# A cross-attention and mixture-of-experts kernel: values projected ahead of the loop, and another order of a tile's work on TensorE

## The diff under test

The four value projections move ahead of the loop's first steps, where they take the place of filler matmuls, into two PSUM banks; ScalarE evicts and masks them after the first `top_T`, and VectorE writes only the column of ones (`lay_sums`). On TensorE a step now goes: key-row scores of tile i, query-row scores of tile i+1, output projection of tile i-3 (it was i-2, at the end), attention and transposes as before, and last the query projection of tile i+2. ScalarE takes the first two exponentials ahead of the second normalisation's, VectorE takes the maximum first in a step and adds the residual later in it, and its late constants move from tile 0 to tile 3. The mask's load is issued after the key loads, and TensorE waits for one more copy ahead of the first `gate_up`.

```diff
--- before.py
+++ after.py
@@ -210,7 +210,7 @@
         ld_query, ld_const, ld_keys, ld_values, ld_mask, ld_mask_k, ld_raw0, ld_pads = (sem(n) for n in ("ld_query", "ld_const", "ld_keys", "ld_values", "ld_mask", "ld_mask_k", "ld_raw0", "ld_pads"))
         dv_zero, st_zero, dv_link, pe_keys, pe_vals, dv_keys = (sem(n) for n in ("dv_zero", "st_zero", "dv_link", "pe_keys", "pe_vals", "dv_keys"))
         dv_vals, dv_minus, po_clear = (sem(n) for n in ("dv_vals", "dv_minus", "po_clear"))
-        dv_masked = sem("dv_masked")
+        dv_masked, dv_keep, ac_vals = sem("dv_masked"), sem("dv_keep"), sem("ac_vals")
         ld_xa, ld_xr = sems("ld_xa", UNROLL), sems("ld_xr", 2)
         st_x1, st_xn2, st_xT = sems("st_x1", 2), sems("st_xn2", 2), sems("st_xT", 2)
         dv_bn1, dv_ag1, dv_bn2, dv_ag2 = (sem(n) for n in ("dv_bn1", "dv_ag1", "dv_bn2", "dv_ag2"))
@@ -507,7 +507,7 @@
 
             def project_values(b):
                 for k, kp in ((0, P), (1, DC - P)):
-                    last = mm(ps[0:M, S0 + 2, 0:D], ctx_s[0:kp, k, cut(b * M, M)], wv_s[0:kp, k, :],
+                    last = mm(ps[0:M, S0 + 2 + b // 2, cut(b % 2 * D, D)], ctx_s[0:kp, k, cut(b * M, M)], wv_s[0:kp, k, :],
                               start=k == 0, stop=k == 1)
                 last.then_inc(pe_vals, 1)
 
@@ -567,6 +567,20 @@
                 return i
 
             def step(s, has, tile, batch):
+                if has(0):
+                    if tile(0) == 0:
+                        pe.wait_ge(ac_vals, B)
+                        pe.wait_ge(dv_vals, 1)
+                    if tile(0) == 0:
+                        pe.wait_ge(dv_minus, 1)
+                        pe.wait_ge(dv_masked, 2)
+                    if has(-1):
+                        pe.wait_ge(ac_exp, 4 * tile(-1) + 4)
+                    if has(-4):
+                        pe.wait_ge(dv_x1, tile(-4) + 1)
+                    score_T(batch(0), s % 2)
+                    pe.wait_ge(ac_top, tile(0) + 1)
+                    subtract_top()
                 if has(1):
                     pe.wait_ge(dv_qt, tile(1) + 1)
                     if tile(1) % (TILES // B) == 0:
@@ -579,20 +593,19 @@
                         pe.wait_ge(ac_top, tile(0) + 1)
                     score(batch(1), (s + 1) % 2)
                     if tile(1) == 0:
-                        fill_time(6)
-                if has(0):
-                    if tile(0) < B:
-                        pe.wait_ge(dv_vals, tile(0) + 1)
-                    if tile(0) == 0:
-                        pe.wait_ge(dv_minus, 1)
-                        pe.wait_ge(dv_masked, 2)
-                    if has(-1):
-                        pe.wait_ge(ac_exp, 4 * tile(-1) + 4)
-                    if has(-3):
-                        pe.wait_ge(dv_x1, tile(-3) + 1)
-                    score_T(batch(0), s % 2)
-                    pe.wait_ge(ac_top, tile(0) + 1)
-                    subtract_top()
+                        project_values(2)
+                        project_values(3)
+                if has(-3):
+                    pe.wait_ge(dv_ont, tile(-3) + 1)
+                    if tile(-3) == 0:
+                        pe.wait_ge(ld_const, 32)
+                    if has(0):
+                        pe.wait_ge(ac_exp, 4 * tile(0) + 1)
+                    elif has(-4):
+                        pe.wait_ge(dv_x1, tile(-4) + 1)
+                    for k in range(KT):
+                        last = mm(ps[:, banks(tile(0))[2], 0:D], attT[:, k, :], wo_s[:, k, :], start=k == 0, stop=k == KT - 1)
+                    last.then_inc(pe_wo, 1)
                 if has(-1):
                     if has(1):
                         pe.wait_ge(dv_max, 4 * tile(1) + 1)
@@ -647,24 +660,9 @@
                     pe.wait_ge(ac_rows, tile(2) + 1)
                     query()
                     if tile(2) == 0:
-                        fill_time(4)
-                if has(-2):
-                    pe.wait_ge(dv_ont, tile(-2) + 1)
-                    if tile(-2) == 0:
-                        pe.wait_ge(ld_const, 32)
-                    if has(0):
-                        pe.wait_ge(ac_exp, 4 * tile(0) + 1)
-                    elif has(-3):
-                        pe.wait_ge(dv_x1, tile(-3) + 1)
-                    for k in range(KT):
-                        last = mm(ps[:, banks(tile(0))[2], 0:D], attT[:, k, :], wo_s[:, k, :], start=k == 0, stop=k == KT - 1)
-                    last.then_inc(pe_wo, 1)
-                if has(1) and tile(1) < B:
-                    if tile(1) == 0:
                         pe.wait_ge(ld_values, 16)
-                    else:
-                        pe.wait_ge(ac_exp, 4 * tile(0) + 3)
-                    project_values(tile(1))
+                        project_values(0)
+                        project_values(1)
 
             phase_a(pe, step, -2, TILES, with_batch=True)
 
@@ -712,6 +710,7 @@
 
 
             pe.wait_ge(po_wlo, TILES)
+            pe.wait_ge(dv_ont, TILES - 1)
             gate_up(0, 0, (0,))
             peeled(step, TILES + 1, batch=True)
             gate_up(0, 0, (1,))
@@ -742,9 +741,9 @@
 
         @block.scalar
         def _(ac):
-            ac.dma_start(mask_s[:], mask.rearrange("b k -> (b k)").unsqueeze(0).partition_broadcast(P)).then_inc(ld_mask, 16)
             ac.dma_start(raw[:, cut(0, 2 * D)], ctx_w[:, cut(2 * B * M, 2 * D)]).then_inc(ld_keys, 16)
             ac.dma_start(context[:, 0:2 * B * M], ctx_w[:, 0:2 * B * M]).then_inc(ld_keys, 16)
+            ac.dma_start(mask_s[:], mask.rearrange("b k -> (b k)").unsqueeze(0).partition_broadcast(P)).then_inc(ld_mask, 16)
             ac.dma_start(mask_k[0:M, :], mask_t).then_inc(ld_mask_k, 16)
             ac.dma_start(context[:, 2 * B * M:], ctx_w[:, KEY_COLS:]).then_inc(ld_values, 16)
 
@@ -763,16 +762,16 @@
                     if has(0):
                         ac.wait_ge(pe_rows, tile(0) + 1)
                     normalise(xn[:, s % 2, :], xa[:, (s + 2) % UNROLL, :], mv1[:, s % 2, :]).then_inc(ac_xn, 1)
+                if has(0):
+                    ac.wait_ge(pe_st, tile(0) + 1)
+                    soften(0, s % 2)
+                    soften(1, s % 2)
                 if has(-LX):
                     ac.wait_ge(po_dev2, tile(-LX) + 1)
                     if has(-LX - 2):
                         ac.wait_ge(pe_rows, tile(-2) + 3)
                         ac.wait_ge(st_xn2[s % 2], uses(tile(-LX - 2), s % 2, 2) * 16)
                     normalise(xn2[:, s % 2, :], x1[:, s % 2, :], mv2[:, s % 2, :]).then_inc(ac_xn2, 1)
-                if has(0):
-                    ac.wait_ge(pe_st, tile(0) + 1)
-                    soften(0, s % 2)
-                    soften(1, s % 2)
                 if has(-1):
                     ac.wait_ge(pe_o, tile(-1) + 1)
                     copy(o_s[:].rearrange("p n t -> p (n t)"), ps[:, G0, :]).then_inc(ac_o, 1)
@@ -787,6 +786,13 @@
                 if has(1):
                     ac.wait_ge(pe_top, tile(1) + 1)
                     copy(top_T, ps[:, G0 + 3, 0:P]).then_inc(ac_top, 1)
+                    if tile(1) == 0:
+                        ac.wait_ge(po_clear, 1)
+                        ac.wait_ge(dv_keep, 1)
+                        for b in range(B):
+                            ac.wait_ge(pe_vals, b + 1)
+                            nc.scalar.activation(vals[0:M, b, :, 0:HD], ps[0:M, S0 + 2 + b // 2, cut(b % 2 * D, D)].rearrange("k (h c) -> k h c", h=H),
+                                                 ACT.Copy, scale=keep_v[0:M, b:b + 1]).then_inc(ac_vals, 1)
                 if has(0):
                     soften(2, s % 2)
                     soften(3, s % 2)
@@ -939,7 +945,7 @@
             def value_masks():
                 dv.wait_ge(ld_mask_k, 16)
                 link(V.tensor_copy(keep_k[0:M], mask_k[0:M]))
-                link(V.tensor_tensor(keep_v[0:M], keep_k[0:M], none[0:M], ALU.max))
+                V.tensor_tensor(keep_v[0:M], keep_k[0:M], none[0:M], ALU.max).then_inc(dv_keep, 1)
 
             def by_batch(ap, b, n):
                 return ap[:, :, cut(b * M, n * M)].rearrange("p k (b m) -> p k b m", m=M)
@@ -967,13 +973,11 @@
                     i = V.tensor_scalar(keys[:, cut(b, n), :, cut(e * M, M)].rearrange("p b k m -> p k b m"), by_batch(keys_m, b, n), parity[:, e:e + 1], None, ALU.mult)
                 i.then_inc(dv_keys, 1)
 
-            def lay_values(b):
-                if b == 0:
-                    dv.wait_ge(po_clear, 1)
-                dv.wait_ge(pe_vals, b + 1)
-                V.tensor_scalar(vals[0:M, b, :, 0:HD], ps[0:M, S0 + 2, 0:D].rearrange("k (h c) -> k h c", h=H),
-                                keep_v[0:M, b:b + 1], None, ALU.mult)
-                V.tensor_copy(vals[0:M, b, :, HD], keep_v[0:M, b:b + 1].to_broadcast([M, H])).then_inc(dv_vals, 1)
+            def lay_sums():
+
+                dv.wait_ge(po_clear, 1)
+                dv.wait_ge(dv_keep, 1)
```

(39 more changed lines are left out.)

## The computation

```python
def _L0_xattn_ref(x, context, context_mask, Wq, Wk, Wv, Wo):
    q = (x @ Wq).reshape(B, N, HEADS, hd).transpose(0, 2, 1, 3)
    k = (context @ Wk).reshape(B, M, HEADS, hd).transpose(0, 2, 1, 3)
    v = (context @ Wv).reshape(B, M, HEADS, hd).transpose(0, 2, 1, 3)
    scores = jnp.einsum('bhid,bhjd->bhij', q, k) * scale
    scores = jnp.where(context_mask[:, None, None, :], scores, max_neg)
    attn = jax.nn.softmax(scores, axis=-1)
    out = jnp.einsum('bhij,bhjd->bhid', attn, v)
    return out.transpose(0, 2, 1, 3).reshape(B, N, DIM) @ Wo
...
# _L0_ffn_ref: a shared SwiGLU expert (256 -> 1024 -> 256) for every token, and 2 of 7 routed ones,
# weighted by the two largest softmax probabilities of the router
x = x + _L0_xattn_ref(_layernorm(x), ctx_768, mask, Wq, Wk, Wv, Wo)
x = x + _L0_ffn_ref(_layernorm(x), ...)
```

## Where the time went without the edit

| what | value |
|---|---|
| time, median of 3 runs | 1193.41 us (1193.36 to 1198.24) |
| the profiled execution | 1193.05 us, its span 1191.3 us |
| busy: TensorE / VectorE / ScalarE / GpSimd | 1151.4 / 589.4 / 453.5 / 360.0 us |
| chain that ended last | TensorE 89%; line 705 (gate and up matmuls, 4992 of them) 47%, line 691 (down) 23% |
| TensorE busy, 40:220 us | 179.3 of 180 us |
| TensorE busy, 220:260 us | 33.9 of 40 us |

### Its profile

The page is one execution under the profiler, slowest core; times in us unless marked ns, Lnnn a source line. Parts: engine busy times, 40 slices in busy tenths (PEclk is TensorE's granted clock), DMA queues, the critical chain, the costliest instruction groups (busy, mean ns, idle before and its releaser), DMA issues.

```text
span 1191.3 us, 30084 instructions
## 1 busy us (share of the span) xinstructions
PE 1151.4 (97%) x11646; PEld 1109.6 (93%) x11647; DVE 589.4 (49%) x1294; ACT 453.5 (38%) x810; POOL 360.0 (30%) x473
## 2 busy tenths in 40 slices
PE   7999999989999999999999999999999999999995
PEld 5788888789999999998999999999999999999995
DVE  5777777548334333353436454544345346334342
ACT  2576666545232322342324343323233225223221
POOL 1244444300777000022332322223323323323222
PEclk8999999989999999999999999999999999999998
DMA  3433332342521111114213242412114112112111
GB/s 106 161 108 102 103 108 87 108 175 73 117 45 36 53 53 40 39 41 138 35 31 101 63 128 33 128 31 35 31 22 141 27 26 35 27 26 35 26 27 18
DMA packets 66729, 81.00 MB, mean 68 GB/s; under 512 B 18136, under 2 KB 60632, under 8 KB 65624
## 3 DMA queue, kind: packets, MB, share of 16 engines
q1 hardware_dynamic: 48976, 41.13, 12.0%
q0 software_dynamic: 16160, 19.22, 10.2%
q10 hardware_dynamic: 1528, 19.75, 4.3%
HBM read 53.26 MB, written 27.03 MB: 67 GB/s over the span
## 4 chain that ended last, share of the span: by engine, by line
PE 89%; DMA 4%; issue 2%; DVE 2%; ACT 1%; POOL 1%; POOLq 0%; ACTq 0%; SPq 0%; DVEq 0%
PE ps L705 47%; PE ps L691 23%; PE ps L531 3%; PE ps L554 3%; PE ps L547 2%; PE ps L660 2%; PE ps L566 2%; PE ps L523 2%; DMA out_rows<-arena,rows_s 2%; PE ps L677 1%; PE ps L637 1%; DMA arena<-xT_d 1%; PE ps L538 1%; DMA routes<-in_ctx_w 1%; DVE w_lo L1125 1%
## 5 line engine op out<-in xcount | busy, mean ns | idle before, releaser
L705 PE MATMUL ps<-xT_hi,w_hi 128*128 128x256 f32 x1664 | 473.0, 284 | 4.2 <-DVE arena L1085 2.9
L705 PE MATMUL ps<-xT_lo,w_hi 128*128 128x256 f32 x1664 | 472.3, 284 | 0.0
L705 PE MATMUL ps<-xT_hi,w_lo 128*128 128x256 f32 x1664 | 472.1, 284 | 0.0
L821 ACT ACTIVATE arena<-ps 128x512 f32<-128x512 f32 x208 | 124.1, 597 | 534.9 <-PE ps L705 534.9
L705 PEld LDWEIGHTS ps<-xT_hi,w_hi 128*128 128x128 f32 x1664 | 320.7, 193 | 4.7 <-issue 2.2
L705 PEld LDWEIGHTS ps<-xT_lo,w_hi 128*128 128x128 f32 x1664 | 320.8, 193 | 0.1
L705 PEld LDWEIGHTS ps<-xT_hi,w_lo 128*128 128x128 f32 x1664 | 320.7, 193 | 0.0
L1085 DVE TENSOR_TENSOR arena<-arena,ps 128x512 f32<-128x512 f32 x208 | 142.8, 687 | 330.9 <-PE ps L705 327.4
L456 POOL DMA_INDIRECT out_rows<-arena,rows_s x74 | 119.4, 1613 | 432.7 <-DVE rows_s L1108 389.3
L691 PE MATMUL ps<-w_hi,hid_hi 128*128 128x256 f32 x832 | 239.3, 288 | 0.2 <-issue 0.2
L691 PE MATMUL ps<-w_lo,hid_hi 128*128 128x256 f32 x832 | 236.3, 284 | 0.0
(11 more groups left out here) (147 smaller groups left out, 1092.7 us busy)
## 6 DMA issues: line engine op xcount, KB each, us to landing
raw<-in_experts ACTq DMA_DIRECT2D x6, 3072.0 KB, 11.0
arena<-in_x SPq DMA_DIRECT2D x64, 128.0 KB, 2.5
raw<-in_experts SPq DMA_DIRECT2D x2, 3072.0 KB, 11.1
x_d<-x SPq DMA_DIRECT2D x32, 128.0 KB, 2.1
xn_d<-xn SPq DMA_DIRECT2D x32, 128.0 KB, 2.5
xT_d<-both_T SPq DMA_DIRECT2D x32, 128.0 KB, 2.2
arena<-xT_d SPq DMA_DIRECT2D x16, 256.0 KB, 2.9
arena<-x_d SPq DMA_DIRECT2D x16, 256.0 KB, 3.0
```

What stands on the lines that cost most here:

```text
L705: i = mm(ps[:, bank, cut(f * BLK, BLK)], w[par][:, cut(o, P)], a[:, k, :], start=k == 0 and n == 0, stop=k == KT - 1 and n == 2)
L821: nc.scalar.activation(gate[:, p % 2, :], ps[:, GATE + p % 2, :], ACT.Silu).then_inc(b_silu[p], 1)
```

## Forecast, written ahead of the run

TensorE was taken to set the pace in the attention loop of 32 tiles, 6.40 us a step. The terms -4.5 + 1.4 + 2.2 gave -0.9 us, so 1192.5 us, no change, with a range of 1187 to 1198 us.

## On the chip

Change in run time: +0.31%.

The kernel after the change took 1196.9 us in the median (1194.2 to 1201.8, 12 runs), the kernel before 1193.47 us (1191.8 to 1198.2, 12 runs): a ratio of 1.0031 with a 95% interval of 1.0019 to 1.0044. It is slightly slower. The profiled execution after took 1199.83 us with a span of 1198.1 us, so it is one of the longer runs, 6.8 us over the span of before where the medians differ by 3.4.

What follows compares the result with a forecast made beforehand.

Steps and rivals of the forecast that it cites:

- the start and the first tiles: Start of the attention loop: value projections leave its path; gains of 1, 3 and about 0.5 us, together -4.5 us.
- the steady loop: Attention loop in steady state: about +0.05 us a step, over 28 steps +1.4 us.
- the end: Last output projection comes behind the second gate/up group, which no longer covers the last tile's normalisation: +2.2 us.
- one new wait: Steady step: key-row scores follow the query at once and need all four exponentials of the tile before; about +0.05 us net.
- The pause of 0.33 us that was to go: Steady step, weight loading before the query-row scores, said to wait for VectorE's query copy; goes, perhaps 0.08 us was lost time.
- the saving of 0.08 us: Steady step: the part of the 0.33 us pause before the query-row scores that was perhaps time lost.
- The early values: Start: value projections replace filler matmuls and leave the loop's path; 1 us at the first key-row scores, 3 for three projections.
- 3 for the projections: First tiles: the value projections of tiles 1 to 3, 1.02 us each, leave the loop's path; gain 3 us.
- 0.5 for waits: First tiles: short waits behind the value projections go; gain about 0.5 us.
- The strongest way to slower: Exponentials' wait costs 0.2 us in each of 28 steps, tail another 4 us on lowered clock: about 1200 us; slower 0.10.

## Review

### Why the prediction was wrong

**Main cause.** The change is two changes that cancel. The earlier loads and values gain: with them and the old order of a step the kernel took 1182.57 us, 11.4 us less than before in the same session (ratio 0.9902). The new order of a step, key-row scores first and the output projection three tiles back, costs more: with it as well the kernel takes 1196.9 us, 14.3 more. In the profiles the third gate and up group begins 13.8 us later with it (255.08 us instead of 241.29), 1.5 of them by a lower clock in one execution. The balance is the measured +3.4 us (ratio 1.0031; the kernel before took 1194.01 us in the session of the 11.4 and 1193.47 in that of the 3.4); no change, 1192.5 us, had been forecast. By stretch, -4.5 us was forecast for the start and the first tiles and -8.1 came, +1.4 for the steady loop and +7.65 came, +2.2 for the end and +6.0 came. That 1196.9 us still lies inside the stated 1187 to 1198 us is luck: large errors of opposite sign cancelled.

**The step of the loop, forecast 0.05 us longer, became 0.27 us longer (6.40 to 6.67).** This is the step of the reasoning that failed: it left a wait out and counted a saving that did not come. It counted one new wait, that of the key-row scores for the four exponentials of the tile before, and that one is there: from the query projection to what follows it takes 1.12 us instead of 1.00. It left out the second. The output projection had moved to a place where the exponentials of the same tile have only just started, and it writes the bank that the first of them reads. After the score matmuls TensorE stops 0.20 us for it in every step. With that wait moved to the second exponential, 0.48 us later, the step grew from 6.67 to 7.15 us, so there is no slack around it.

Piece by piece, from start to start on TensorE: query projection 1.12 us (it was 1.00), the two groups of scores 2.16 with the stop of 0.20 in them (2.09), output projection 1.03 (0.95), all else 2.36 in both. The sum is 0.12 + 0.07 + 0.08 = 0.27 us. The scores by themselves thus became 0.13 us shorter side by side, which the stop more than takes back. The chain of waits after runs through the scores, the first exponential, the output projection, the attention, the transposes and the query projection to the next scores; the exponentials that these also wait for end at 124.40, just ahead of them (124.45). From tile 4 to tile 31 the loop lost 7.65 us in 27 steps.

**The pause of 0.33 us that was to go was probably not a wait for what it named.** It stood in front of the query-row scores before the change and was put down to VectorE's copy of the query. That copy ran from 128.03 to 128.42 in the timeline before, with the loads starting at 128.54:

```profile
127.59 1.03 PE L660 MATMUL ps<-consts_s,attT 128*128 128x256 f32 x4
...
128.03 0.39 DVE L1050 COPY qT<-ps 128x256 f32<-128x256 f32 x1
```

But the same 0.33 us stands after the change in front of the attention's weight loads, put down to a maximum in four parts (126.48 to 128.11), of which only the first, ended near 126.89 by a quarter of its time, is waited for, 0.75 us ahead of the loads at 127.64. In both places what goes before is the output projection, four matmul records of 256 columns each, so the pause follows the projection about. It does not follow it everywhere: in the last steps, where 128x128 weights come next, the next matmul begins 0.77 to 0.86 us after the projection. From the start of the projection to the start of what follows it took 0.95 us before (127.59 to 128.54) and 1.03 us after (126.61 to 127.64): the saving of 0.08 us that was counted did not come, and 0.08 more was lost.

**The start gained 7.3 us, for another reason than the one given.** The forecast credited the value projections and said nothing of the mask's load, which the change issues behind the two loads of the keys. With that move alone the first key-row scores came at 19.57 us instead of 25.85, and the kernel took 1189.83 us (ratio 0.9953). Two effects make up most of it: the context's load landed 4.6 us after its issue instead of 7.2, which removed 2.80 us of idle time behind the filler matmuls, and the key projection then took 2.87 us instead of 5.37. Before, the granted clock over 10 to 20 us was 0.55, mostly the lower of its two levels (1.2 GHz), after that idle time; with the load moved it was 1.00. The Trainium skill, "TensorE: Matmul & The Clock Gate", part 1, says that idling drops TensorE to 1.2 GHz and that activity brings 2.4 back; the trace agrees, with 5.37 against 2.87 us for the same eight matmul records. The Trainium skill, "DMA: Bandwidth & Descriptors", section "Issuing engines are not separate DMA queues", says that transfers interleave on the same engines whoever issued them. That a load of 38.5 KB ahead of them held two loads of 256 and 308 KB back this much (5.5 and 7.2 us to landing, 3.4 and 4.6 without it) is measured here; why it does so is not.

**The early values gained nothing at the first scores and two thirds of the forecast behind them.** With the load moved, adding them left the first key-row scores where they were (19.57 and 19.64 us), where 1 us had been forecast. From tile 0 to tile 4 they saved 2.2 us (25.80 to 23.57), where 3 for the projections and 0.5 for waits had been forecast.

**The end: the mechanism was right, its size nearly so, and two other losses were not forecast.** The last output projection behind the second gate and up group was to cost 2.2 us, because that group no longer covers the last tile's normalisation. The stretch from the last key-row scores to the third group grew by 6.0 us in the profile. Of these, 3.5 us lie behind the second group (8.50 us to the third instead of 4.97). Put back alone, the last projection took this piece away and added 0.9 us ahead of the second group: 2.65 us net, in the median 3.2 (1196.9 to 1193.7 us). The forecast took off the cover of the group and left out the lower clock behind the longer idle time: the last transposes took 0.69 us instead of 0.44 and the router's matmuls 1.02 instead of 0.61. Another 1.4 us is the first group, which ran partly at the lower clock, 4.4 us instead of 3.05. With the last projection put back, and with only the wait for the exponential moved, it took 2.94 us behind nearly the same idle time (1.57 and 1.56 us), so this piece belongs to one execution and not to the order. The last 1.1 us lie ahead of the first group; 0.78 of them are the output projection's wait for the first exponential, as in the loop.

**The strongest way to slower was named rightly** (a wait of 0.2 us a step and 4 us more at the end, 1200 us), but as a side case, and with the exponentials of the tile before as its cause.

### What to carry to other kernels

When work moves within a step of a software pipeline, list for each moved operation who last touched the buffer that it writes, and how long ago in the new order; an operation put directly behind the producer of its bank's reader pulls that reader into the cycle. A releaser named beside an idle time is only a candidate: look at when it ended, and at whether the same pause follows the operation ahead of it. And take the smallest lines of a diff as seriously as its title: one load issued two places later was worth 4.2 us here, the new order that gave the change its name cost some 14.

### What was not expected of the hardware

A mask load of 38.5 KB issued first delayed the 308 KB behind it from 4.6 to 7.2 us after issue, far more than the 0.42 us that its issue took. The key projection behind the single idle time of 2.80 us took 2.5 us longer, at a granted clock of 0.55. At the end of the first part nearly the same idle time (1.56 to 1.57 us) was followed by a first gate and up group partly at the lower clock in one execution (4.44 us) and at full speed in the five other profiles (2.94 to 3.06 us).
